# Attention scores in batches of four steps, with score banks shared by later stages

## The chip, the cores and the metric

The kernel runs on one core of a Trainium2 chip. The metric is the device time of one execution in microseconds; the time before is the median of three runs.

## The reference

One transformer layer on x of shape 4 x 1024 x 256: a layer norm, then windowed attention and a mixture of experts, both added to x. What is computed, cut to its core:

```python
xn = _layernorm(x)
# attention: 16 heads of 16, windows of 64 that see themselves and the window before
scores = jnp.einsum('bhnqd,bhnkd->bhnqk', qb, k_kv) * scale
scores = jnp.where(_band_mask(nb), scores, NEG_INF)
attn = jax.nn.softmax(scores, axis=-1)
ob = jnp.einsum('bhnqk,bhnkd->bhnqd', attn, v_kv)
attention = merged(ob) @ w_out
# experts: 8, top 2, capacity 1024 rows each, hidden 1024
h = jax.nn.relu(jnp.einsum('ecm,emh->ech', disp, w1) + b1[:, None, :])
y = jnp.einsum('ech,ehm->ecm', h, w2) + b2[:, None, :]
out = x + attention + sum_of_gated(y)
```

`merged` and `sum_of_gated` stand for the reshape of the heads and for the gate-weighted sum over each token's two experts.

## The kernel before

After a norm phase and a routing phase, one layer phase does attention and experts together, as a software pipeline over 146 steps t. Attention has 128 steps: 8 units of 512 tokens, 16 steps each; a step handles one pair of heads over four query windows (softmax rows on 128 partitions, four blocks of 128 x 128). The expert products run 12 steps behind (LEAD), one 128-wide chunk of the hidden layer in a step. Every engine walks the same t in program order; the LAG numbers say how many steps after its scores a stage of attention runs. On TensorE a step is: first expert product, scores (on even t, for two steps), transposes of probabilities, value products (every fourth step), second expert product, and an item (a q, k, v, x-transpose, output or gather product, which goes through the bank psA). All eight PSUM banks are in use: two for scores, one each for transposed probabilities, value products and items, three for the experts.

Of the kernel before, what the change touches and what calls it, by code (L numbers as in the profile page):

```python
# [19 lines left out]
P = 128  # L20
# [6 lines left out]
HC = H // P  # L27
# [540 lines left out]
def layer_phase(nc, m, x, xn_dram, w1, w2, b2, out):  # L568
# [12 lines left out]
    LEAD = 12  # L581
    LAG_N, LAG_T, LAG_V, LAG_O, LAG_H, LAG_Y = 2, 3, 4, 5, 6, 2
    LAST = LEAD + MT + LAG_Y + 3
    PR, PTR, HR = 4, 8, 3
    ITEM_AT = {0: ("x", 0), 3: ("x", 1), 4: ("q", 0), 5: ("k", 0), 6: ("o", 0), 7: ("o", 1), 8: ("q", 1), 11: ("k", 1),
               12: ("v", 0), 13: ("v", 1)}

    ctx = ExitStack()
    with ctx:
# [30 lines left out]
        psS = [ps("a_psS0"), ps("a_psS1")]  # L620
        psP, psO, psA = ps("a_psP"), ps("a_psO"), ps("a_psA")
# [22 lines left out]
        def item_at(t):  # L644

            mm = t - LEAD
            for k, back in ((0, 3), (1, 2)):
                if (mm + back) % HC == 0 and 0 <= (mm + back) // HC < HALVES:
                    return "t", k, (mm + back) // HC
            u, s = t // STEPS, t % STEPS  # L650
            if s not in ITEM_AT:
                return None
            kind, j = ITEM_AT[s]
            u = u - 1 if kind == "o" else u + 1
            return (kind, j, u) if 0 <= u < UNITS else None

        order = [item_at(t) for t in range(LAST + 1)]
        n_of = {item: n for n, item in enumerate(i for i in order if i)}
        x_of = {item: n for n, item in enumerate(i for i in order if i and i[0] == "x")}
        last_chunk = lambda mm: mm % HC == HC - 1  # L660
# [27 lines left out]
        @block.sync  # L688
        def _(sp):
            def load_w1(n):  # L690
                e, c = divmod(n, HC)
                sp.dma_start(raw1[:, n % RAW, :, :], w1v[:, e * KD:(e + 1) * KD, c * P:(c + 1) * P]).then_inc(raw1_in[n % RAW], 16)

            def load_w2(n):
                sp.dma_start(raw2[:, n % RAW, :], w2v[:, n, :]).then_inc(raw2_in[n % RAW], 16)

            def load_b2(e):
                sp.dma_start(b2b[:, e % 2, :], b2[e:e + 1, :].broadcast_to([P, D])).then_inc(b2_in[e % 2], 16)

            sp.sem_inc(shift_in, 16)  # L700
            sp.dma_start(xnr[:, :, :], xnv[:, UT:2 * UT, :]).then_inc(xn_in, 16)
            for r in range(RAW):
                sp.sem_inc(raw2_in[r], 16)
                load_w1(HC + r)
            for e in range(2):
                load_b2(e)
            sp.dma_start(flat, x.rearrange("b l d -> (b l) d")).then_inc(base_in, 16)

            for t in range(LAST + 1):
                mm, u, s = t - LEAD, t // STEPS, t % STEPS  # L710
                if s == 0 and u + 1 < UNITS:
                    if u:

                        sp.wait_ge(item_free, n_of["k", 1, u] + 1)
                        sp.wait_ge(s_done, u * STEPS)
                    sp.dma_start(kT[(u + 1) % 2][:, :, 0:WIN], kT[u % 2][:, :, UL:UL + WIN]).then_inc(halo_in, 16)
                if s == 4 and u + 2 < UNITS:
                    sp.wait_ge(item_done, n_of["x", 1, u + 1] + 1)
                    sp.dma_start(xnr[:, :, :], xnv[:, (u + 2) * UT:(u + 3) * UT, :]).then_inc(xn_in, 16)
                if s == 15 and u + 1 < UNITS:  # L720
                    sp.wait_ge(item_free, n_of["v", 1, u + 1] + 1)
                    new, old = (u + 1) % 2, u % 2
                    sp.dma_start(vs[new][0:WIN, 0:1, :], va[old][WIN:P, UT - 1:UT, :]).then_inc(shift_in, 16)
                    sp.dma_start(vs[new][0:WIN, 1:UT, :], va[new][WIN:P, 0:UT - 1, :]).then_inc(shift_in, 16)
                    sp.dma_start(vs[new][WIN:P, :, :], va[new][0:WIN, :, :]).then_inc(shift_in, 16)
                done = w1_chunk(mm - 1)
                if done and done[0] * HC + done[1] + RAW < E * HC:
                    n = done[0] * HC + done[1]
                    sp.wait_ge(w1l_done, n - HC + 1)
                    load_w1(n + RAW)  # L730
                done = w2_chunk(mm - 1)
                if done and done[0] * HC + done[1] + RAW < E * HC:
                    n = done[0] * HC + done[1]
                    sp.wait_ge(w2l_done, n + 1)
                    load_w2(n + RAW)
                if mm > 0 and mm % (2 * HC) == 2 and 2 <= mm // (2 * HC) + 1 < E:
                    e = mm // (2 * HC) + 1
                    sp.wait_ge(pre_done, UT * (2 * (e - 2) + 2))
                    load_b2(e)
            for j in range(UT):  # L740
                sp.wait_ge(row_out[j], 16 * HALVES)
            sp.wait_ge(sum_out, 16 * UNITS)

        @block.gpsimd
        def _(pool):
# [9 lines left out]
            def gather_old(H, j):  # L755
                at = H * UT + j
                pool.wait_ge(base_in, 16)
                if H:
                    for i in range(UT):
                        pool.wait_ge(row_out[i], 16 * H)  # L760
                if H:
                    pool.wait_ge(sum_out, 16 * ((H + 1) // 2))
                pool.indirect_dma_start(ys[:, j, :], None, flat,  # L763
                                        bass.IndirectOffsetOnAxis(ap=m.token_of[:, at:at + 1], axis=0)).then_inc(old_in[j], 16)
# [7 lines left out]
            for t in range(LAST + 1):  # L772
# [18 lines left out]
                if i == 5 and t % STEPS == 9 and 0 <= t // STEPS - 1 < UNITS:  # L791
                    u = t // STEPS - 1
# [19 lines left out]
        def _(act):  # L812
            for t in range(LAST + 1):
                mm, a = t - LEAD, t - 1
                if 0 <= a < AT:
# [5 lines left out]
                    ins.then_inc(exp_done, 1)  # L821
                item = order[t - 1] if t else None
# [30 lines left out]
                G = group_at(t, LAG_O)  # L853
                if G is not None:
                    act.wait_ge(pv_done, G + 1)
                    if G >= 2:
                        act.wait_ge(o_low, G - 1)
                    act.activation(of[:, G % 2, :, :], group_out[:, :, 0, :], ACT.Copy, scale=parity[:, 0:1]).then_inc(o_even, 1)
                G = group_at(t, LAG_H)
                if G is not None:  # L860
                    act.wait_ge(o_free, G + 1)
                    if G >= STEPS // GRP and G % (STEPS // GRP) == 0:
                        act.wait_ge(item_done, n_of["o", 1, G // (STEPS // GRP) - 1] + 1)
# [9 lines left out]
        def _(dve):  # L873
            for t in range(LAST + 1):
# [14 lines left out]
                if item and item[0] not in "qv":  # L889
# [14 lines left out]
                    else:  # L904
                        dve.wait_ge(item_done, n_of[item] + 1)
                        if u and j == 0:
                            dve.wait_ge(sum_out, 16 * u)
                        dve.tensor_copy(res[:, 2 * j:2 * j + 2, :], psA[:, :].rearrange("p (n d) -> p n d", n=2))\
                            .then_inc(item_free, 1)
                if a < AT:  # L910
# [3 lines left out]
                    dve.wait_ge(s_done, a + 1)  # L914
                    for j in range(BLK):
                        band = 1 if u % 2 == 0 and s // GRP % 2 == 0 and j == 0 else 0
                        dve.tensor_tensor_reduce(  # L917
                            out=pr[:, a % PR, j, :], in0=psS[a % 2][:, j * P:(j + 1) * P], in1=m.mask[:, band, :],
# [7 lines left out]
                if 0 <= a < AT:  # L926
# [3 lines left out]
                    dve.tensor_copy(pT[:, a % PTR, :, :].rearrange("p c q -> p (c q)"), psP[:, :]).then_inc(pT_done, 1)  # L930
                G = group_at(t, LAG_O)
                if G is not None:
                    dve.wait_ge(o_even, G + 1)
                    dve.scalar_tensor_tensor(of[:, G % 2, :, :], group_out[:, :, 1, :], parity[:, 1:2], of[:, G % 2, :, :],
                                             ALU.mult, ALU.add).then_inc(o_free, 1)
# [28 lines left out]
        def _(pe):  # L964
# [28 lines left out]
            def item_product(item):  # L993
                kind, j, u = item
                if n_of[item]:
                    pe.wait_ge(item_free, n_of[item])
                if kind in "tx":
# [22 lines left out]
            def scores(t):  # L1020
                u, s = t // STEPS, t % STEPS
                if s == 0 and u:
                    pe.wait_ge(item_free, n_of["k", 1, u] + 1)
                    pe.wait_ge(halo_in, 16 * u)
                if t:
                    pe.wait_ge(max_done, t * BLK)
                mt, half = s // (2 * GRP), s // GRP % 2
                for j in range(BLK):
                    blk = half * BLK + j
                    for i in range(2):  # L1030
                        c = (s + i) % GRP
                        rows = slice(32 * c, 32 * c + 32)
                        ins = pe.matmul(psS[i][:, j * P:(j + 1) * P],  # L1033
                                        qz[u % 2][rows, mt, blk, :, :].rearrange("p s t -> p (s t)"),
                                        kT[u % 2][rows, mt, blk * WIN:blk * WIN + 2 * WIN], start=True, stop=True)
                        if j == BLK - 1:
                            ins.then_inc(s_done, 1)

            def turned(a):
                pe.wait_ge(norm_done, a + 1)  # L1040
                if a:
                    pe.wait_ge(pT_done, a)
                for j in range(BLK):
                    ins = pe.transpose(psP[:, j * P:(j + 1) * P], pr[:, a % PR, j, :], m.eye[:, :])  # L1044
                ins.then_inc(t_done, 1)

            def values(G):
# [5 lines left out]
                if G:  # L1053
                    pe.wait_ge(o_free, G)
# [9 lines left out]
            for t in range(LAST + 1):  # L1064
# [3 lines left out]
                if t % 2 == 0 and t < AT:  # L1068
                    scores(t)
                if 0 <= t - LAG_T < AT:  # L1070
                    turned(t - LAG_T)
# [5 lines left out]
                if order[t]:  # L1077
                    item_product(order[t])
# [58 lines left out]
```

## Time and profile before

| What | Value |
|---|---|
| time, median of 3 runs | 742.15 us (740.62 to 743.34) |
| profiled execution's own time | 742.92 us |
| its span in the trace | 741.1 us |
| TensorE matmul busy | 687.9 us (93%) |
| TensorE weight load busy | 591.2 us (80%) |
| VectorE busy | 519.6 us (70%) |
| ScalarE busy | 486.1 us (66%) |
| GpSimd busy | 498.1 us (67%) |
| mean granted TensorE clock | 0.965 |

Busy times are of one execution. PE is TensorE's matmul side, PEld its weight loads, DVE is VectorE, ACT ScalarE and POOL GpSimd. A float32 matmul of the scores or the value products shows as two records in the trace. Starts of neighbouring records say more of the rate than durations do, because matmuls overlap. The chain of waits walks back from the last instruction and says which engine held the end up.

### The profile page before, as it was taken

What the parts mean: (1) busy time and instruction counts of PE and PEld (TensorE: products, weight loads), DVE (VectorE), ACT (ScalarE), POOL (GpSimd) and SP (SyncE); (2) the same over time, 40 slices, a digit from 0 to 9 for tenths busy, and PEclk for the clock granted to TensorE, in tenths of its full rate; (3) what the DMA queues carried; (4) which work ended last, traced back from release to release, by engine and by line L of the source; (5) the groups of instructions that cost most, each with busy time, mean ns of one, the idle gap of its engine ahead of it and who ended that gap; (6) DMA issues with size and microseconds to landing.
All of it is one profiled execution on the core that took longest, in us unless ns stands there. A gap on an engine that the chain in (4) does not pass through costs nothing.

```text
span 741.1 us, 17527 instructions
## 1 busy us (share of the span) xinstructions
PE 687.9 (93%) x5816; PEld 591.2 (80%) x5817; DVE 519.6 (70%) x1949; ACT 486.1 (66%) x1570; POOL 498.1 (67%) x835
## 2 busy tenths in 40 slices
PE   5655889999999999999999999999999999999984
PEld 3344668888888888888888888888888888887873
DVE  7984676676878677766877687867776777678432
ACT  4654777767677667766776777676776677586421
POOL 4543766857877577767685777757777777678324
PEclk7987699999999999999999999999999999999998
DMA  9825712314422323233331433333322432142021
GB/s 308 262 43 139 247 41 66 96 52 93 117 82 89 80 81 113 81 68 105 104 96 58 93 105 87 88 75 86 110 60 59 104 111 67 59 93 67 29 58 59
DMA packets 60331, 70.97 MB, mean 96 GB/s; under 512 B 12323, under 2 KB 52516, under 8 KB 60176
## 3 DMA queue, kind: packets, MB, share of 16 engines
q1 hardware_dynamic: 46448, 39.99, 18.2%
q0 software_dynamic: 13440, 29.81, 15.6%
q8 instruction: 47, 0.77, 0.4%
q14 instruction: 44, 0.36, 0.2%
q10 hardware_dynamic: 352, 0.04, 0.0%
HBM read 48.28 MB, written 21.23 MB: 94 GB/s over the span
## 4 chain that ended last, share of the span: by engine, by line
PE 75%; POOL 5%; issue 4%; DMA 3%; DVE 1%; ACT 1%; POOLq 0%; DVEq 0%; ACTq 0%; SPq 0%
PE m_psF L50 21%; PE a_psA L50 10%; PE a_psS L1033 9%; PE a_psP L1044 8%; PE m_psY L988 8%; PE m_psY L989 7%; PE m_psY L990 7%; PE a_psO L1060 4%; PE a_psA L1004 3%; POOL a_p L779 2%; DMA out<-a_res 2%; POOL out L769 1%; POOL m_y L763 1%; DMA a_xnr<-xn_scratch 1%; DVE m_y L960 0%
## 5 line engine op out<-in xcount | busy, mean ns | idle before, releaser
L779 POOL TENSOR_SCALAR a_p<-a_p,a_rsum 128x128 f32<-128x128 f32 x512 | 235.4, 501 | 86.3 <-DVE a_rsum L924 85.5
L819 ACT ACTIVATE a_p<-a_p,a_nmax 128x128 f32<-128x128 f32 x512 | 199.5, 396 | 26.5 <-DVE a_nmax L917 26.4
L849 ACT ACTIVATE m_hf<-m_psF,b1T 128x512 f32<-128x512 f32 x128 | 88.0, 688 | 147.9 <-PE m_psF L50 145.5
L917 DVE CUSTOM_DVE_ANT_0 a_p<-a_psS,mask 128x128 f32<-128x128 f32 x512 | 117.5, 284 | 74.5 <-PE a_psS L1033 74.4
L988 PE MATMUL m_psY<-m_w2h,m_hh 128*128 128x256 f32 x512 | 154.7, 302 | 4.7 <-DVE m_y L881 4.7
L989 PE MATMUL m_psY<-m_w2l,m_hh 128*128 128x256 f32 x512 | 144.7, 283 | 0.0
L990 PE MATMUL m_psY<-m_w2h,m_hl 128*128 128x256 f32 x512 | 144.2, 282 | 0.0
L988 PEld LDWEIGHTS m_psY<-m_w2h,m_hh 128*128 128x128 f32 x512 | 96.9, 189 | 11.8 <-issue 11.5
L50 PE MATMUL m_psF<-m_xh,w1h 128*128 128x512 f32 x256 | 105.2, 411 | 0.0
L930 DVE COPY a_pT<-a_psP 128x512 f32<-128x512 f32 x128 | 85.4, 667 | 26.6 <-PE a_psP L1044 26.5
L769 POOL DMA_INDIRECT out<-m_y,row_of x64 | 64.5, 1007 | 58.7 <-DVE m_y L881 46.0
L50 PE MATMUL m_psF<-m_xh,w1l 128*128 128x512 f32 x256 | 101.1, 395 | 0.0
L50 PE MATMUL m_psF<-m_xl,w1h 128*128 128x512 f32 x256 | 101.1, 395 | 0.0
L886 DVE TENSOR_TENSOR m_hl<-m_hf,m_hh 128x512 fp32r<-128x512 f32 x128 | 91.9, 719 | 12.1 <-ACT m_hh L852 12.1
L819 ACT ACTIVATION_READ_ACCUMULATOR a_p<-a_p,a_nmax 128x1 f32 x512 | 99.1, 194 | 0.0
L989 PEld LDWEIGHTS m_psY<-m_w2l,m_hh 128*128 128x128 f32 x512 | 97.2, 190 | 0.3
L990 PEld LDWEIGHTS m_psY<-m_w2h,m_hl 128*128 128x128 f32 x512 | 97.3, 190 | 0.0
L763 POOL DMA_INDIRECT m_y<-out,token_of x64 | 65.8, 1028 | 45.0 <-DMA out<-a_res 31.2
L852 ACT ACTIVATE m_hh<-m_psF,b1T 128x512 fp32r<-128x512 f32 x128 | 87.2, 681 | 0.0
L1044 PE MATMUL a_psP<-eye,a_p 128*128 128x128 f32 x512 | 81.8, 283 | 3.0 <-DVE a_pT L930 2.2
L1044 PEld LDWEIGHTS a_psP<-eye,a_p 128*128 128x128 f32 x512 | 59.5, 143 | 20.6 <-issue 3.6
L752 POOL DMA_INDIRECT m_xg<-xn_scratch,token_of x64 | 63.8, 996 | 14.8 <-issue 14.7
(187 smaller groups left out, 1307.1 us busy)
## 6 DMA issues: line engine op xcount, KB each, us to landing
raw<-in_L_ffn_w SPq DMA_DIRECT2D x60, 128.0 KB, 2.4
m_raw<-in_L_ffn_w SPq DMA_DIRECT2D x56, 128.0 KB, 2.4
n_xin<-in_L_attn_x SPq DMA_DIRECT2D x8, 512.0 KB, 7.6
xn_scratch<-n_xn SPq DMA_DIRECT2D x8, 512.0 KB, 7.9
out<-a_res POOLq DMA_DIRECT2D x8, 512.0 KB, 5.9
a_xnr<-xn_scratch SPq DMA_DIRECT2D x7, 512.0 KB, 3.7
raw<-in_L_ffn_w SPq DMA_DIRECT2D x1, 1024.0 KB, 10.9
vs<-va SPq DMA_DIRECT2D x4, 256.0 KB, 4.3
```

What stands on the lines that cost most here:

```text
L50: last = pe.matmul(out, a, b, start=(n_start and i == 0), stop=(n_stop and i == n - 1))
L779: ins = pool.tensor_scalar(e, e, rsum[:, a % PR, j:j + 1], 0.0, ALU.mult, ALU.add)
L819: ins = act.activation(e, e, ACT.Exp, scale=-1.0, bias=nmax[:, a % PR, j:j + 1], accum_out=sums[:, a % PR, j:j + 1])
L849: act.activation(hf[:, mm % 2, :], psF[:, :], ACT.Relu, bias=bias)
L852: act.activation(hh[:, mm % HR, :], psF[:, :], ACT.Relu, bias=bias).then_inc(hh_done, 1)
L886: dve.tensor_tensor(hl[:, n % HR, :], hf[:, n % 2, :], hh[:, n % HR, :].bitcast(fp32), ALU.subtract)\
L917: dve.tensor_tensor_reduce(out=pr[:, a % PR, j, :], in0=psS[a % 2][:, j * P:(j + 1) * P], in1=m.mask[:, band, :], scale=-(DH ** -0.5), sca ...
L930: dve.tensor_copy(pT[:, a % PTR, :, :].rearrange("p c q -> p (c q)"), psP[:, :]).then_inc(pT_done, 1)
L988: pe.matmul(place, high[:, tok], w2h[:, c, :], start=(c == 0 and j % 2 == 0), stop=False, skip_group_check=True)
L989: pe.matmul(place, high[:, tok], w2l[:, c, :], start=False, stop=False, skip_group_check=True)
L990: last = pe.matmul(place, low[:, tok], w2h[:, c, :], start=False, stop=(c == HC - 1), skip_group_check=True)
L1044: ins = pe.transpose(psP[:, j * P:(j + 1) * P], pr[:, a % PR, j, :], m.eye[:, :])
```

## The change

The scores of four steps are issued as one batch on every fourth t. The four steps use the four 32-row groups of the array and write four banks. The banks for transposed probabilities and for value products are gone: transposed probabilities of a step go to the item bank (every fourth step) or to score bank 0 once that has been read, value products to score bank 1. LAG_V, LAG_O and LAG_H grow to 7, 8 and 9, LEAD to 13; the items move to other steps, the transfers for halo, xn rows and shifted values too, and the output transposition buffer is freed in two halves.

```diff
@@ -578,12 +578,17 @@
...
     MT = HALVES * HC
-    LEAD = 12
-    LAG_N, LAG_T, LAG_V, LAG_O, LAG_H, LAG_Y = 2, 3, 4, 5, 6, 2
+    LEAD = 13
+    LAG_N, LAG_T, LAG_V, LAG_O, LAG_H, LAG_Y = 2, 3, 7, 8, 9, 2
     LAST = LEAD + MT + LAG_Y + 3
     PR, PTR, HR = 4, 8, 3
-    ITEM_AT = {0: ("x", 0), 3: ("x", 1), 4: ("q", 0), 5: ("k", 0), 6: ("o", 0), 7: ("o", 1), 8: ("q", 1), 11: ("k", 1),
-               12: ("v", 0), 13: ("v", 1)}
+
+
+    ITEM_AT = {1: ("q", 1, 0), 5: ("k", 1, 0), 6: ("v", 0, 0), 7: ("v", 1, 0), 9: ("o", 0, -1), 13: ("o", 1, -1),
+               8: ("x", 0, 1), 12: ("x", 1, 1), 14: ("q", 0, 1), 15: ("k", 0, 1)}
+    TAIL = {AT + 8: ("o", 0, UNITS - 1), AT + 9: ("o", 1, UNITS - 1)}
+    SUM_AT = {(u + 2) * STEPS + 2: u for u in range(UNITS - 1)}
+    SUM_AT[AT + 10] = UNITS - 1
...
@@ -617,8 +622,12 @@
...
         res = sb("a_res", [P, UT, D], fp32)
-        psS = [ps("a_psS0"), ps("a_psS1")]
-        psP, psO, psA = ps("a_psP"), ps("a_psO"), ps("a_psA")
+        psS = [ps(f"a_psS{i}") for i in range(GRP)]
+        psA = ps("a_psA")
+
+
+        psP = [psA, psS[0], psS[0], psS[0]]
+        psO = psS[1]
...
@@ -647,16 +656,21 @@
...
                     return "t", k, (mm + back) // HC
+            if t in TAIL:
+                return TAIL[t]
             u, s = t // STEPS, t % STEPS
-            if s not in ITEM_AT:
+            if s not in ITEM_AT or t >= AT:
                 return None
-            kind, j = ITEM_AT[s]
-            u = u - 1 if kind == "o" else u + 1
-            return (kind, j, u) if 0 <= u < UNITS else None
+            kind, j, near = ITEM_AT[s]
+            u += near
+            return (kind, j, u) if (0 if kind == "o" else 1) <= u < UNITS else None
...
         n_of = {item: n for n, item in enumerate(i for i in order if i)}
+        items_before = lambda t: sum(1 for i in order[:t] if i)
+
         x_of = {item: n for n, item in enumerate(i for i in order if i and i[0] == "x")}
+        sums_before = lambda t: sum(1 for at in SUM_AT if at < t)
         last_chunk = lambda mm: mm % HC == HC - 1
...
@@ -708,18 +722,18 @@
...
                 mm, u, s = t - LEAD, t // STEPS, t % STEPS
-                if s == 0 and u + 1 < UNITS:
+                if s == 5 and u + 1 < UNITS:
                     if u:
                         sp.wait_ge(item_free, n_of["k", 1, u] + 1)
-                        sp.wait_ge(s_done, u * STEPS)
+                        sp.wait_ge(s_done, u * (STEPS // GRP))
                     sp.dma_start(kT[(u + 1) % 2][:, :, 0:WIN], kT[u % 2][:, :, UL:UL + WIN]).then_inc(halo_in, 16)
-                if s == 4 and u + 2 < UNITS:
+                if s == 12 and u + 2 < UNITS:
                     sp.wait_ge(item_done, n_of["x", 1, u + 1] + 1)
                     sp.dma_start(xnr[:, :, :], xnv[:, (u + 2) * UT:(u + 3) * UT, :]).then_inc(xn_in, 16)
-                if s == 15 and u + 1 < UNITS:
-                    sp.wait_ge(item_free, n_of["v", 1, u + 1] + 1)
-                    new, old = (u + 1) % 2, u % 2
+                if s == 8 and 0 < u < UNITS:
+                    sp.wait_ge(item_free, n_of["v", 1, u] + 1)
+                    new, old = u % 2, (u - 1) % 2
                     sp.dma_start(vs[new][0:WIN, 0:1, :], va[old][WIN:P, UT - 1:UT, :]).then_inc(shift_in, 16)
...
@@ -758,8 +772,8 @@
...
                         pool.wait_ge(row_out[i], 16 * H)
-                if H:
-                    pool.wait_ge(sum_out, 16 * ((H + 1) // 2))
+                if sums_before(LEAD + H * HC + 6):
+                    pool.wait_ge(sum_out, 16 * sums_before(LEAD + H * HC + 6))
                 pool.indirect_dma_start(ys[:, j, :], None, flat,
...
@@ -788,8 +802,8 @@
...
                         scatter(H, j)
-                if i == 5 and t % STEPS == 9 and 0 <= t // STEPS - 1 < UNITS:
-                    u = t // STEPS - 1
+                if t in SUM_AT:
+                    u = SUM_AT[t]
                     pool.wait_ge(item_free, n_of["o", 1, u] + 1)
...
@@ -819,6 +833,12 @@
...
                     ins.then_inc(exp_done, 1)
+                G = group_at(t, LAG_O)
+                if G is not None:
+                    act.wait_ge(pv_done, G + 1)
+                    if G >= 2:
+                        act.wait_ge(o_low, G - 1)
+                    act.activation(of[:, G % 2, :, :], group_out[:, :, 0, :], ACT.Copy, scale=parity[:, 0:1]).then_inc(o_even, 1)
                 item = order[t - 1] if t else None
...
@@ -850,17 +870,12 @@
...
                     act.activation(hh[:, mm % HR, :], psF[:, :], ACT.Relu, bias=bias).then_inc(hh_done, 1)
-                G = group_at(t, LAG_O)
-                if G is not None:
-                    act.wait_ge(pv_done, G + 1)
-                    if G >= 2:
-                        act.wait_ge(o_low, G - 1)
-                    act.activation(of[:, G % 2, :, :], group_out[:, :, 0, :], ACT.Copy, scale=parity[:, 0:1]).then_inc(o_even, 1)
                 G = group_at(t, LAG_H)
...
                     act.wait_ge(o_free, G + 1)
-                    if G >= STEPS // GRP and G % (STEPS // GRP) == 0:
-                        act.wait_ge(item_done, n_of["o", 1, G // (STEPS // GRP) - 1] + 1)
+                    if G >= STEPS // GRP and G % (STEPS // GRP) < 2:
+
+                        act.wait_ge(item_done, n_of["o", G % (STEPS // GRP), G // (STEPS // GRP) - 1] + 1)
                     act.activation(o_cols(oTh, G), of[:, G % 2, :, :], ACT.Copy).then_inc(o_high, 1)
...
@@ -907,15 +922,20 @@
...
                             .then_inc(item_free, 1)
+                G = group_at(t, LAG_O)
+                if G is not None:
+                    dve.wait_ge(o_even, G + 1)
+                    dve.scalar_tensor_tensor(of[:, G % 2, :, :], group_out[:, :, 1, :], parity[:, 1:2], of[:, G % 2, :, :],
+                                             ALU.mult, ALU.add).then_inc(o_free, 1)
                 if a < AT:
...
                         dve.wait_ge(t_done, a - PR + 1)
-                    dve.wait_ge(s_done, a + 1)
+                    dve.wait_ge(s_done, a // GRP + 1)
                     for j in range(BLK):
...
                         dve.tensor_tensor_reduce(
-                            out=pr[:, a % PR, j, :], in0=psS[a % 2][:, j * P:(j + 1) * P], in1=m.mask[:, band, :],
+                            out=pr[:, a % PR, j, :], in0=psS[a % GRP][:, j * P:(j + 1) * P], in1=m.mask[:, band, :],
                             scale=-(DH ** -0.5), scalar=BIG, op0=ALU.add, op1=ALU.min,
...
@@ -927,12 +947,7 @@
...
                         dve.wait_ge(pv_done, (a - PTR) // GRP + 1)
-                    dve.tensor_copy(pT[:, a % PTR, :, :].rearrange("p c q -> p (c q)"), psP[:, :]).then_inc(pT_done, 1)
-                G = group_at(t, LAG_O)
-                if G is not None:
-                    dve.wait_ge(o_even, G + 1)
-                    dve.scalar_tensor_tensor(of[:, G % 2, :, :], group_out[:, :, 1, :], parity[:, 1:2], of[:, G % 2, :, :],
-                                             ALU.mult, ALU.add).then_inc(o_free, 1)
+                    dve.tensor_copy(pT[:, a % PTR, :, :].rearrange("p c q -> p (c q)"), psP[t % GRP][:, :]).then_inc(pT_done, 1)
                 G = group_at(t, LAG_H)
...
@@ -990,10 +1005,14 @@
...
-            def item_product(item):
+            def item_product(item, t):
                 kind, j, u = item
...
+
+                turns = min(t - LAG_T + (1 if t % GRP == 0 else 0), AT)
+                if turns > 0:
+                    pe.wait_ge(pT_done, turns)
                 if kind in "tx":
...
@@ -1018,30 +1037,42 @@
...
                 u, s = t // STEPS, t % STEPS
-                if s == 0 and u:
-                    pe.wait_ge(item_free, n_of["k", 1, u] + 1)
-                    pe.wait_ge(halo_in, 16 * u)
+                mt, half = s // (2 * GRP), s // GRP % 2
+                if u and half == 0:
+                    pe.wait_ge(item_free, n_of["k", mt, u] + 1)
+                    if mt == 0:
+                        pe.wait_ge(halo_in, 16 * u)
                 if t:
...
                     pe.wait_ge(max_done, t * BLK)
-                mt, half = s // (2 * GRP), s // GRP % 2
+                    if t > LAG_T:
+                        pe.wait_ge(pT_done, t - LAG_T)
+                    if t >= LAG_O:
+                        pe.wait_ge(o_free, (t - LAG_O) // GRP + 1 if (t - LAG_O) % GRP == GRP - 1 else (t - LAG_O) // GRP)
                 for j in range(BLK):
                     blk = half * BLK + j
-                    for i in range(2):
-                        c = (s + i) % GRP
+                    for c in range(GRP):
                         rows = slice(32 * c, 32 * c + 32)
-                        ins = pe.matmul(psS[i][:, j * P:(j + 1) * P],
+                        ins = pe.matmul(psS[c][:, j * P:(j + 1) * P],
                                         qz[u % 2][rows, mt, blk, :, :].rearrange("p s t -> p (s t)"),
                                         kT[u % 2][rows, mt, blk * WIN:blk * WIN + 2 * WIN], start=True, stop=True)
-                        if j == BLK - 1:
-                            ins.then_inc(s_done, 1)
-
-            def turned(a):
+                ins.then_inc(s_done, 1)
+
+            def turned(t):
+                a = t - LAG_T
                 pe.wait_ge(norm_done, a + 1)
...
                     pe.wait_ge(pT_done, a)
+                if t % GRP == 0:
+                    if items_before(t):
+                        pe.wait_ge(item_free, items_before(t))
+                else:
+
+                    pe.wait_ge(max_done, min(t, AT) * BLK)
                 for j in range(BLK):
-                    ins = pe.transpose(psP[:, j * P:(j + 1) * P], pr[:, a % PR, j, :], m.eye[:, :])
+                    ins = pe.transpose(psP[t % GRP][:, j * P:(j + 1) * P], pr[:, a % PR, j, :], m.eye[:, :])
                 ins.then_inc(t_done, 1)
...
@@ -1050,8 +1081,8 @@
...
                 pe.wait_ge(pT_done, (G + 1) * GRP)
-                if G:
-                    pe.wait_ge(o_free, G)
+
+                pe.wait_ge(max_done, min(G * GRP + GRP - 1 + LAG_V, AT) * BLK)
                 for j in range(BLK):
...
@@ -1065,17 +1096,17 @@
...
                     first_product(mm)
-                if t % 2 == 0 and t < AT:
+                if t % GRP == 0 and t < AT:
                     scores(t)
                 if 0 <= t - LAG_T < AT:
-                    turned(t - LAG_T)
+                    turned(t)
                 G = group_at(t, LAG_V)
...
                 if order[t]:
-                    item_product(order[t])
+                    item_product(order[t], t)
...
```

## Rows read from the trace of the kernel before

**Rows 1.** Busy time by stretch: start:end, length, each engine, granted clock, DMA share, GB/s.

```profile
90.00:110.00 20.00, 16.66 (x178) 13.30 (x179) 14.93 (x76) 15.63 (x64) 14.11 (x34) 1.00 0.13 36
...
150.00:300.00 150.00, 150.00 (x1330) 130.63 (x1330) 110.88 (x431) 106.62 (x352) 107.89 (x179) 1.00 0.32 87
```

**Rows 2.** The chain of waits from 400 to 430 us: start, us, what.

```profile
400.10 1.01 PE a_psO L1060 x32
...
405.55 1.09 PE a_psS L1033 x16
406.64 0.59 PE a_psP L1044 x4
...
411.45 0.44 PE a_psP L1044 x4
```

**Rows 3.** Timeline: start, us, engine, line, op, what, count, idle before.

```profile
405.48 0.97 PEld L1033 LDWEIGHTS a_psS<-k,q 32*128 32x128 f32 x16 [0.37 <-issue]
...
405.59 0.69 ACT L849 ACTIVATE m_hf<-m_psF,b1T 128x512 f32<-128x512 f32 x1 [3.08 <-PE m_psF L50]
```

## The prediction

> From 110 us to about 600 us the matrix engine is the limit: it is busy for all 150 us of a 150 us stretch at a granted clock of 1.00, while the vector, scalar and pool engines are busy for about 110 [rows 1]. There a microsecond taken from it is a microsecond of the end.
>
> Scores of two steps cost it 1.09 us on the chain, and the transposes right behind them 0.59 instead of the 0.44 that they cost elsewhere, so a pair costs 1.24 us over its surroundings [rows 2]. The pair uses two of four row groups: 16 records 0.05 us apart. If four row groups run at once, 32 records take what 16 took, about 1.1 us; the value products, 32 records over four column groups, took 1.01 [rows 2]. Then each four steps save one pair, 1.24 us. Of 32 such batches three lie in the unsaturated start: 29 x 1.24 = 36 us. If instead the weight loads, each 128 columns wide, go one after the other at the 0.05 us seen between them (0.97 us for 16) [rows 3], 32 take about 1.9 us, and four steps save only about 0.4 us, some 12 us in all. The rows do not separate the two; I hold the first for somewhat likelier.
>
> Against it: one more attention step before the expert products begin. In that stretch the matrix engine is busy 16.7 of 20 us [rows 1], so the step costs 2 to 3 us. The shared banks add waits: transposes of every fourth step wait until the item of the step before is copied out, and items wait for probability copies. The scalar engine had idled 3.08 us for the products in such a step [rows 3], so most of this is hidden; I allow 0.2 us a batch, 6 us. The sum is 742 - 36 + 3 + 6 = 715 us.
>
> The strongest way to a slower end: loads are serial, and the copies that free the shared banks come 1.2 us late in each of 32 batches, giving 742 - 12 + 3 + 38 = 771 us.
>
> I predict 715 us, with 702 to 737 as the range; chances 0.87 faster, 0.07 within 0.5%, 0.06 slower.

## The result and the profile after

| What | Before | After |
|---|---|---|
| time, median | 741.14 us (5 runs, 740.13 to 743.34) | 711.56 us (5 runs, 706.50 to 712.31) |
| ratio, 95% interval | | 0.9584 (0.9547 to 0.9622) |
| profiled execution's own time | 742.92 us | 706.50 us |
| its span | 741.1 us | 704.7 us |
| TensorE matmul busy | 687.9 us | 647.6 us |
| VectorE busy | 519.6 us | 516.9 us |

The change makes the kernel faster by 29.6 us (4.0% by the two medians, 4.2% by the ratio above). The profile of after is of its fastest execution, 5.1 us below the median, and that of before lies 1.8 us above its median, so the two spans differ by more than the medians do: 36.4 us. The start of the run varies, as the experiments show.

Busy time by stretch after the change, columns as in [rows 1]:

```profile
67.00:90.00 23.00, 11.77 (x96) 8.79 (x96) 13.42 (x90) 15.11 (x74) 16.17 (x38) 0.56 0.79 265
90.00:110.00 20.00, 14.13 (x150) 10.91 (x151) 15.14 (x71) 15.35 (x59) 13.61 (x27) 0.91 0.25 75
...
150.00:300.00 150.00, 150.00 (x1396) 131.84 (x1395) 115.19 (x447) 113.08 (x373) 118.26 (x193) 1.00 0.35 95
300.00:450.00 150.00, 150.00 (x1402) 132.19 (x1400) 115.05 (x453) 114.19 (x375) 118.54 (x193) 1.00 0.35 96
450.00:600.00 150.00, 149.86 (x1393) 131.58 (x1393) 115.27 (x453) 113.44 (x370) 118.04 (x190) 1.00 0.34 91
```

The matrix engine still shows no free time in the middle. The others do more in the same 150 us (vector 115 instead of 111, pool 118 instead of 108) because more steps fit in. The start, 67 to 110 us, is different: the matrix engine is busy 25.9 us of 43 there.

The chain of waits after, as in [rows 2]:

```profile
408.90 1.01 PE a_psS L1091 x32
...
418.96 1.10 PE a_psS L1058 x32
420.06 0.59 PE a_psA L1075 x4
...
423.46 0.44 PE a_psS L1075 x4
```

32 score records now take 1.10 us; in [rows 2], 16 took 1.09. The transposes behind a batch still take 0.15 us more than the others. The timeline after, as in [rows 3]:

```profile
418.88 0.98 PEld L1058 LDWEIGHTS a_psS<-a_k,a_q 32*128 32x128 f32 x32 [0.37 <-issue]
...
418.99 0.69 ACT L869 ACTIVATE m_hf<-m_psF,b1T 128x512 f32<-128x512 f32 x1 [1.53 <-PE m_psF L50]
```

32 weight loads fit into the 0.98 us that 16 needed, and the scalar engine's idle time ahead of such an activation was 1.53 us here instead of 3.08.

### The profile page after: what moved, and what is told of

It is laid out like the page before. It is cut to its first block, busy times and chain, and to the rows that moved or that the text cites. A ratio compares the mean times of both kernels' runs of the same rounds, so it can differ in the third digit from the quotient of the medians.

```text
span 704.7 us, 17620 instructions
## 1 busy us (share of the span) xinstructions
PE 647.6 (92%) x5816; PEld 560.1 (79%) x5817; DVE 516.9 (73%) x1949; ACT 486.1 (69%) x1570; POOL 507.7 (72%) x835
## 4 chain that ended last, share of the span: by engine, by line
PE 81%; issue 3%; DVE 2%; POOL 2%; DMA 2%; ACT 1%; POOLq 0%; DVEq 0%
PE m_psF L50 24%; PE a_psA L50 11%; PE m_psY L1003 9%; PE m_psY L1004 8%; PE m_psY L1005 8%; PE a_psS L1075 6%; PE a_psS L1058 5%; PE a_psS L1091 5%; PE a_psA L1023 3%; PE a_psA L1075 2%; ACT a_p L833 1%; DMA out<-a_res 1%; POOL out L783 1%; DVE m_y L896 0%; DVE a_p L937 0%
## 5 line engine op out<-in xcount | busy, mean ns | idle before, releaser
L793 POOL TENSOR_SCALAR a_p<-a_p,a_rsum 128x128 f32<-128x128 f32 x512 | 250.1, 524 | 65.4 <-DVE a_rsum L944 63.9
L1003 PEld LDWEIGHTS m_psY<-m_w2h,m_hh 128*128 128x128 f32 x512 | 96.4, 188 | 8.0 <-issue 7.6
L777 POOL DMA_INDIRECT m_y<-out,token_of x64 | 63.5, 992 | 47.4 <-DMA out<-a_res 33.7
L1005 PEld LDWEIGHTS m_psY<-m_w2h,m_hl 128*128 128x128 f32 x512 | 96.4, 188 | 0.0
L950 DVE COPY a_pT<-a_psS 128x512 f32<-128x512 f32 x96 | 64.4, 671 | 21.2 <-PE a_psS L1075 21.2
L1075 PE MATMUL a_psS<-eye,a_p 128*128 128x128 f32 x384 | 60.1, 281 | 10.1 <-POOL a_p L793 5.9
L1075 PEld LDWEIGHTS a_psS<-eye,a_p 128*128 128x128 f32 x384 | 48.8, 145 | 24.1 <-POOL a_p L793 6.8
```

The costliest lines, as they stand in the source:

```text
L793: ins = pool.tensor_scalar(e, e, rsum[:, a % PR, j:j + 1], 0.0, ALU.mult, ALU.add)
L1003: pe.matmul(place, high[:, tok], w2h[:, c, :], start=(c == 0 and j % 2 == 0), stop=False, skip_group_check=True)
L1005: last = pe.matmul(place, low[:, tok], w2h[:, c, :], start=False, stop=(c == HC - 1), skip_group_check=True)
L1075: ins = pe.transpose(psP[t % GRP][:, j * P:(j + 1) * P], pr[:, a % PR, j, :], m.eye[:, :])
```

## The experiments

Each run was timed in rounds beside the kernel before on the same chip; a time of the kernel before that is told with a run is that of its rounds. From each profile I take three numbers: the start of the first expert product (the front), the distance to the start of the last one (the body), and the rest of the span (the tail).

### Row groups: the same batch in two other orders

```diff
-                for j in range(BLK):
-                    blk = half * BLK + j
-                    for c in range(GRP):
+                for j, c in [(j, h + i) for h in (0, 2) for j in range(BLK) for i in range(2)]:
+                        blk = half * BLK + j
```

> The changed kernel with its batch of 16 score matmuls in another order: row groups 0 and 1 for all four blocks, then 2 and 3. Batch size, banks, waits and lags stay. If the gain is four row groups running at once, a batch grows from 1.10 us by the 0.85 us that the second half then takes by itself, to about 1.95 us, and the kernel by 32 x 0.85 = 27 us, to about 738 us. If the gain came from fewer batches (half as many changes of the array's tiling) and not from running side by side, it stays at 711 us. If in the changed kernel the matrix engine no longer sets the pace, it grows by much less than its batches do.

Measured: 729.39 us (727.14 to 731.91), ratio to before 0.9844 (0.9805 to 0.9882).

```diff
-                for j in range(BLK):
-                    blk = half * BLK + j
-                    for c in range(GRP):
+                for j, c in [(j, c) for c in range(GRP) for j in range(BLK)]:
+                        blk = half * BLK + j
```

> The changed kernel with the batch ordered by row group: all four blocks of group 0, then of 1, 2 and 3, so that neighbouring matmuls share a row group. If the rate is set by each row group on its own, records come 0.107 us apart as in the transposes, a batch takes 32 x 0.107 + 0.25 = 3.7 us and the kernel 32 x 2.6 = 82 us more, about 793 us. If a common limit (the weight loads) sets it and not the row groups, the order changes nothing: 711 us.

Measured: 767.35 us (766.92 to 768.96), ratio 1.0359 (1.0323 to 1.0395). Here is the weight-load engine's timeline of one batch, first in the order by two groups, then in the order by one:

```profile
414.69 1.53 PEld L1057 LDWEIGHTS a_psS<-k,q 32*128 32x128 f32 x32 [0.37 <-issue]
```

```profile
418.51 2.63 PEld L1057 LDWEIGHTS a_psS<-k,q 32*128 32x128 f32 x32 [0.36 <-issue]
```

The same 32 records take 0.98, 1.53 or 2.63 us with four, two or one row group as neighbours. So row groups do run side by side, and weight loads 128 columns wide are not a serial limit at the 0.05 us seen before.

How they do it shows in slices of 0.02 us. The columns are slice, length, busy time of the matrix engine with the number of score records that run in the slice (each for 0.27 us or more), granted clock, DMA share, GB/s. First the changed kernel, then the order by one group:

```profile
419.08:419.10 0.02, 0.02 (x4) 1.00 0.33 102
419.12:419.14 0.02, 0.02 (x8) 1.00 0.28 102
419.22:419.24 0.02, 0.02 (x12) 1.00 0.33 103
```

```profile
418.70:418.72 0.02, 0.02 (x1) 1.00 0.00 0
418.72:418.74 0.02, 0.02 (x2) 1.00 0.00 0
418.80:418.82 0.02, 0.02 (x2) 1.00 1.18 410
418.82:418.84 0.02, 0.02 (x3) 1.00 1.17 410
```

In the changed kernel four records start together, one in each row group, and the next four about 0.11 us later (0.21 between the first four and the second); I call that a round. With one group as neighbour one record starts every 0.11 us. So a row group takes a record every 0.11 us (the 0.107 us expected) in every order, and the rate grows in full with the row groups at work. The 0.05 us a record in the kernel before was the mean of pairs that start together. A batch of the changed kernel is 8 rounds, as a pair of the kernel before was. In the other two orders one set of groups overlaps the next: read record by record, the next set starts 0.55 us after the one before it, when three of its eight rounds are still to come. The profile doesn't name the row group of a record; this is read from the spacing of the starts. That overlap is what my two sizes lacked (0.85 and 2.6 us a batch where 0.55 and 1.65 came): 8 more rounds less 3 are 0.56 us, and 24 less 9 are 1.67.

The bodies bear this out: 585.1 us with four groups, 601.3 and 633.8 us with two and one, so 0.58 and 1.74 us for each of the 28 batches in it. The fronts grew too, from 101.8 to 108.4 and 114.1 us, with the granted clock at 0.50 to 0.59 until 110 us. So that the medians came 17.8 and 55.8 us above the changed kernel, near the 18 and 53 us of 32 longer batches, is in part chance: the profiles grew by 22.8 and 60.9 us.

One thing these runs can't tell apart: each row group here writes a score bank of its own, so records that are neighbours in one row group are also neighbours in one bank. The value products do run four at a time into a single bank (32 records in the 1.01 us above), but there each column group writes partitions of its own.

The Trainium skill, in "TensorEngine Tiling (Array Packing)", section Key Properties, says that different tiles can do weight loads and matmuls in parallel; these three runs agree. In "TensorE: Matmul & The Clock Gate", section "Wait — 56ns, not 53.3ns?", it says that starts of matmuls never come closer than about 25 ns. The trace does not agree for records in different row groups: the four of a round start 7 ns apart, and the slices above have all four within 0.06 us. The mean over the rounds, 0.028 us a record, lies just above the figure.

### Batches: the same batch cut in two

```diff
-                    for c in range(GRP):
+                    for c in (two, two + 1):
...
-                ins.then_inc(s_done, 1)
+                if two:
+                    ins.then_inc(s_done, 1)
...
-                    scores(t)
+                    scores(t, 0)
                 if 0 <= t - LAG_T < AT:
                     turned(t)
+                if t % GRP == 0 and t < AT:
+                    scores(t, 2)
```

> The changed kernel with each batch cut in two: the matmuls of row groups 0 and 1 where the batch was, those of groups 2 and 3 behind the transposes of the step. Everything else stays. A pair cost 1.24 us over its surroundings in the kernel before, 1.09 for itself and 0.15 for the transposes behind it; the batch of four costs 1.25. If that is the whole account of the change, the cut puts back 29 x 1.23 = 36 us, to about 746 us. If the fixed part of a batch is small, it costs about what the other order of one batch did, 18 us, to 729 us.

Measured: 759.77 us (759.39 to 760.52), ratio 1.0254 (1.022 to 1.0289); slower than the kernel before. The chain of waits through one such step:

```profile
414.58 1.09 PE a_psS L1058 x16
415.67 0.59 PE a_psA L1076 x4
416.26 1.09 PE a_psS L1058 x16
417.35 0.32 PE m_psY L1003
...
418.97 0.24 issue
```

Batch, transposes and the first expert matmul behind them take 1.09 + 0.59 + 1.09 + 0.32 = 3.09 us, where the changed kernel takes 1.10 + 0.59 + 0.12 = 1.81. That is 1.28 us a batch. Each half of two row groups takes 8 rounds, so 8 rounds of 0.11 us, 0.89 us, are added. The remaining 0.4 us is coming a second time into the small tiles and out of them: 0.20 in the second half beyond its rounds (1.09 less 0.89) and 0.20 in the expert matmul behind it (0.32 instead of 0.12). Put beside the order by two groups, which keeps one batch and adds 0.55 us, the cut adds 0.73 us more; 0.33 of that is the overlap of three rounds that two separate halves can't have. 28 batches give 36 us of the body's 40.9 (626.0 against 585.1); matrix idle time, about 1 us in each 150 us, is most of the rest. The front grew by 13.0 us, from 101.8 to 114.8; there the granted clock was 0.51 to 0.59 until 110 us. So the first theory held for the body, and the start, which neither theory priced, added the rest (13.0 us in these two profiles, 10.9 against the second profile of the changed kernel, told below).

The Trainium skill, in "TensorEngine Tiling (Array Packing)", section Key Properties, says that a change of tiling mode drains the engine. The 0.37 us of idle weight-load time ahead of every batch (0.04 to 0.05 us between the loads of the first expert products) agrees with it.

### Lead: one step more before, one less after

In the kernel before:

```diff
-    LEAD = 12
+    LEAD = 13
-    ITEM_AT = {0: ("x", 0), 3: ("x", 1), 4: ("q", 0), 5: ("k", 0), 6: ("o", 0), 7: ("o", 1), 8: ("q", 1), 11: ("k", 1),
+    ITEM_AT = {0: ("x", 0), 1: ("x", 1), 4: ("q", 0), 5: ("k", 0), 6: ("o", 0), 7: ("o", 1), 8: ("q", 1), 9: ("k", 1),
-                if i == 5 and t % STEPS == 9 and 0 <= t // STEPS - 1 < UNITS:
+                if i == 4 and t % STEPS == 9 and 0 <= t // STEPS - 1 < UNITS:
```

> The kernel before with a lead of 13 steps alone (two items move to free steps, the sums keep their step). If the added step costs 2 to 3 us, as forecast, it takes about 744.5 us; if the start has room to spare, 742 us.

Measured: 738.91 us (738.07 to 740.82) beside 741.93, ratio 0.9961 (0.9942 to 0.9981). A little faster, against both expectations. In the profiles the front ends at 107.0 us instead of 104.6, and the body shrinks from 620.3 to 614.8, with 6.2 us less matrix work in it: the step's work is in a place where the matrix engine had time.

In the changed kernel:

```diff
-    LEAD = 13
+    LEAD = 12
-    ITEM_AT = {1: ("q", 1, 0), 5: ("k", 1, 0), 6: ("v", 0, 0), 7: ("v", 1, 0), 9: ("o", 0, -1), 13: ("o", 1, -1),
+    ITEM_AT = {3: ("q", 1, 0), 5: ("k", 1, 0), 6: ("v", 0, 0), 7: ("v", 1, 0), 11: ("o", 0, -1), 13: ("o", 1, -1),
-    SUM_AT = {(u + 2) * STEPS + 2: u for u in range(UNITS - 1)}
-    SUM_AT[AT + 10] = UNITS - 1
+    SUM_AT = {(u + 2) * STEPS + 1: u for u in range(UNITS - 1)}
+    SUM_AT[AT + 9] = UNITS - 1
```

> The changed kernel with the expert products 12 steps behind attention again and not 13; two items (q of the second half, first output item) move to steps 3 and 11 since their places fall to the gathered rows, and the sums one step earlier. If the added step of lead costs 2 to 3 us, as forecast, it takes about 709 us; if the lead is free, since items had been moved out of the start, 711 us.

Measured: 709.75 us (708.13 to 710.28), ratio 0.9579 (0.9551 to 0.9606). The front ends at 96.4 us, 5.4 earlier, but the body grows to 589.1 and the tail from 17.8 to 20.8 us. This doesn't tell the two theories apart, as the intervals overlap with that of the changed kernel.

### The changed kernel again

> The changed kernel, unaltered, once more on this chip. Its profiled execution took 706.5 us where its other runs took 711 to 712. If a start at a lower granted clock accounts for that, a profile near 711 us shows the first expert product 4 to 6 us later than the 101.8 us of the first profile and the same 585 us from there to the last one.

Measured: 709.46 us (706.86 to 713.11), ratio 0.9568 (0.9534 to 0.9602). Its profile has a span of 708.2 us, 3.5 above the first. The front ends at 103.9 us (2.1 later), the body is 586.5 us (1.4 longer), the tail the same 17.8 us. In the stretch that follows, the clock is the column 0.55 (it was 0.91 in the first profile):

```profile
67.00:90.00 23.00, 12.66 (x96) 9.52 (x96) 12.99 (x87) 15.06 (x73) 16.04 (x38) 0.50 0.82 266
90.00:110.00 20.00, 15.42 (x107) 11.88 (x108) 13.72 (x69) 11.96 (x48) 11.80 (x26) 0.55 0.22 64
```

From 67 to 108 us this execution ran at the lower level of the clock, 1.2 GHz, so that the first 4 us of this body did too, with single expert matmuls of up to 0.78 us; in the first profile none was over 0.50. That can account for the longer body as well as for the later front. I had expected the front 4 to 6 us later and the body unchanged. Over all eleven executions of the changed kernel the time goes with the mean granted clock: at 0.964 and 0.965 it took 706.5 to 708.2 us, at 0.955 to 0.959 708.9 to 711.6, at 0.949 712.0 to 713.1.

### Filling the start

```diff
+                if 1 <= t < LEAD - 1:
+                    for _ in range(FILL):
+                        pe.matmul(psF[:, :], m.wqkv_h[:, 0, 0:P], m.wqkv_h[:, 0, 0:512], start=True, stop=True)
```

> The changed kernel with six unused matmuls of 512 columns in each step from 1 to 11, into the expert bank that is free there: work added to the start, nothing taken away. If the idle matrix engine at a granted clock of 0.56 is what stretches the start (scores at 2.12 us instead of 1.10), the clock rises and the kernel gets no slower or some us faster, about 708 us. If the start is bound by the softmax chain and transfers alone, the extra 1.4 us a step comes on top wherever it is not hidden, 711 to 720 us.

Measured: 707.14 us (705.85 to 707.52), ratio 0.953 (0.9499 to 0.9561). No slower, though 66 matmuls were added. The changed kernel's start, with its ordinary work, first; then the filled one:

```profile
72.75 2.09 PE L1058 MATMUL a_psS<-k,q 32*128 32x128 f32 x32 [1.10 <-DVE a_pT L950]
```

```profile
74.21 1.17 PE L1058 MATMUL a_psS<-k,q 32*128 32x128 f32 x32 [0.18 <-DVE a_pT L950]
```

The batch ran at full rate and the granted clock was 1.00 from 67 to 110 us, yet the front ended at 102.2 us, within the range of the two profiles without fill. Beside the fastest execution the work at half rate cost nothing that shows; that it was hidden behind the softmax chain is argued, not shown. The intervals of the two ratios overlap. But all five filled executions lie between 705.9 and 707.5 us, at a mean granted clock of 0.977 to 0.982, and nine of the eleven unfilled ones took more, up to 713.1. So the fill probably takes away the slow starts, some 2 to 4 us by the medians, and gives nothing beyond the best of the unfilled ones.

### Slack of the copies that free the banks

```diff
+                    if a:
+                        dve.wait_ge(x_done, a)
+                    dve.tensor_copy(spare[:, :], psP[t % GRP][:, :]).then_inc(x_done, 1)
                     dve.tensor_copy(pT[:, a % PTR, :, :].rearrange("p c q -> p (c q)"), psP[t % GRP][:, :]).then_inc(pT_done, 1)
```

> The changed kernel with one more vector copy of 128 x 512 (0.67 us) in each of the 128 attention steps, from the same bank as the probability copy and ahead of it, into a spare tile. It lengthens just the copies that free the shared banks. Vector time goes from 115 to about 137 us of 150. If the waits on shared banks have slack, as a matrix engine busy 149.86 us of 150 suggests, the kernel takes under 4 us more, up to 715 us. If those copies stand close behind the matrix engine, it takes 10 to 40 us more.

Measured: 724.14 us (722.6 to 724.82), ratio 0.9773 (0.9739 to 0.9806): 12.6 us more, for about 70 us of vector time. The stretch by engine, and then the chain of waits behind a batch:

```profile
150.00:300.00 150.00, 147.90 (x1382) 129.60 (x1381) 131.22 (x473) 111.85 (x366) 115.45 (x186) 1.00 0.34 93
```

```profile
414.04 0.58 DVE a_spare L953
414.61 0.60 DVE a_pT L954
415.21 0.33 DVE a_oTl L958
415.55 0.51 DVE m_w2l L970
416.06 0.59 DVE m_hl L902
```

The matrix engine loses 2.1 us of 150 and the vector engine is on the chain; 5.7 us of the matrix engine's idle time from 150 to 600 us stand in 12 places ahead of the transposes of x rows, which go into the bank that such a copy frees. In the profiles the body grew by 10.9 us and the front by 6.7. So the second theory came nearer: in the changed kernel no such wait shows (149.86 of 150 busy), which means slack, but less than one more copy a step. The added copy also raises the vector engine's load from 115 to 131 us of 150, and this run doesn't tell a late bank from a vector engine that falls behind in some steps.

### Starting the experts earlier

With LEAD = 5, all items keep their steps. The first gathers go ahead of the loop:

```diff
-    LEAD = 13
+    LEAD = 5
...
+            for j in range(UT):
+                gather(0, j)
             for t in range(LAST + 1):
```

> The changed kernel with the expert products 5 steps behind attention and not 13; the first four gathers are issued ahead of the loop. From 67 to 110 us the matrix engine is busy 25.9 of 43 us at a granted clock of 0.56 to 0.91: if that start is idle time that expert products can fill, about 10 us go, to some 700 us. If the start is bound by the vector, scalar and pool engines' softmax chain, to which the expert steps add 2.1 us of scalar and vector work a step, or by transfers, it stays within 3 us of 711 us; the end may grow, since then attention ends last.

Measured: 707.09 us (705.67 to 709.90), ratio 0.9551 (0.9522 to 0.9581). Little gained. The waits from 66 to 95 us name the cause (us in total, times, longest):

```profile
PEld a_psA L1025 <- DMA m_xg<-xn_scratch,token_of: 20.0, 4, 10.8
PE a_psA L1025 <- DMA m_xg<-xn_scratch,token_of: 18.9, 4, 10.5
```

The gathered rows shared the DMA engines (0.80 busy from 67 to 90 us) with the 4 MB copy of x to the output. Held back:

```diff
+            for j in range(UT):
+                sp.wait_ge(xg_in[j], 16)
             sp.dma_start(flat, x.rearrange("b l d -> (b l) d")).then_inc(base_in, 16)
```

> The changed kernel with a lead of 5 and early gathers, and with the 4 MB copy of x to the output held back until the first gathered rows have landed. With lead 5 alone the matrix engine idled 18.9 us for those rows, which share the DMA engines with that copy. If the copy is what delays them, the first expert product starts about 10 us earlier than at 93.1 us and the kernel takes about 698 us; if the gathers are slow by themselves, it stays at 707 us.

Measured: 696.02 us (694.98 to 699.10), ratio 0.9394 (0.9365 to 0.9424), faster than both kernels. The front ends at 81.6 us instead of 93.1; the wait shrank to this:

```profile
PE a_psA L1027 <- DMA m_xg<-xn_scratch,token_of: 6.7, 4, 4.9
```

The held copy alone, in the changed kernel with lead 13 and early gathers:

> The changed kernel with its lead of 13, with the first four gathers ahead of the loop and the 4 MB copy of x held back until they have landed, as in the version with lead 5. That version took 696 us. If the held copy is a gain by itself (earlier x rows and gathers for the start), this one takes about 703 us; if it only frees the early start of the expert products that lead 5 allows, it stays at 709 to 711 us.

Measured: 711.50 us (708.15 to 712.16), ratio 0.9594 (0.9558 to 0.9631). So it is no gain by itself. It pays only where the lead is short enough for the gathered rows to be what the experts wait for.

Filling the remaining wait of the lead-5 version (the fill diff above with twelve matmuls in steps 1 to 3):

> The version with lead 5 and the held copy (696 us), with twelve unused matmuls of 512 columns in each of the steps 1 to 3, where the matrix engine waited 4.86 us for the first gathered rows and ran at a granted clock of 0.70 from 67 to 90 us. In the changed kernel such filling gave back 2 to 4 us. If the low clock costs this start too (scores at 2.09 us, first expert products at up to 0.58 us each), it takes 2 to 3 us less, about 693.5 us; if the fill gets in the way of the first gathered rows, it takes as much more, 698 us.

Measured: 697.69 us (694.83 to 698.27), ratio 0.9407 (0.9378 to 0.9436). No gain: the granted clock rose from 0.70 to 1.00 from 67 to 90 us, but the front ended at 81.5 us as before.

## Why the prediction came out right

The prediction was 715 us, within 702 to 737; the changed kernel took 711.6 us against 741.1.

The main cause: the kernel spends nearly all its time with the matrix engine as the limit, and the 32 score records of four steps, one batch over all four row groups of the array, now take it 1.10 us where two batches of 16 records over two row groups each took 2 x 1.09. With the batch cut in two again, and nothing else altered, the kernel took 759.8 us; with the batch left whole but ordered so that only two row groups are neighbours, 729.4 us.

- **The matrix engine sets the pace.** The prediction took each microsecond off it as a microsecond off the end. That held: from 150 to 600 us it was busy 449.86 of 450 us after the change, and with the batch left whole but only two row groups as neighbours, or one, a batch took 0.55 or 1.65 us longer and the stretch from the first expert product to the last 0.58 or 1.74 us for each of its 28 batches.
- **Four row groups at once, about 1.1 us a batch.** Forecast 1.1 as the likelier case, measured 1.10. Four records start together, one in each row group, every 0.11 us; before, two did. The rival, weight loads one after the other, would have needed 1.9 us; the 32 loads took 0.98.
- **1.24 us saved for each four steps, 36 us in all.** Cutting the batch put back 1.28 us. What the prediction didn't see is how it splits: 0.89 us is eight more rounds of starts at 0.11 us, and 0.4 us is one more entry into the small tiles and exit from them. So some 70% comes from four row groups at work instead of two, and the rest from half as many batches. From the first expert product to the last, the profile shortened by 35.2 us (620.3 to 585.1).
- **3 us for one more step of lead**, the steps by which the expert products run behind attention. Wrong in sign, as far as it could be tried. The kernel before with a lead of 13 alone took 738.9 us beside 741.9. The step's work moves to where the matrix engine has free time, and it takes more out of the saturated part (5.5 us in the profiles) than it adds to the start (2.4). In the changed kernel, a lead of 12 took 709.8 us, which its spread doesn't separate from 711.6.
- **6 us for waits on the shared banks.** Mis-sized: the matrix engine shows 0.14 us of idle time in 450 us. Records overlap by about 0.16 us, so shorter waits would not show, but the sum below leaves no room for 6 us of them. One more 0.67 us vector copy in each step, ahead of the one that frees the bank, cost 12.6 us, so these copies have slack, but not much.
- **A term that was missing.** The change moved four q and k products of the second unit out of the start and into the saturated part: 4 x 1.39 = 5.6 us. The kernel with the cut batch bears it out: it has nearly the score pairs of the kernel before, and took 5.7 us more from the first expert product to the last (626.0 against 620.3). The start, left with less matrix work (25.9 us busy of 43, where it was 32.9), ran at a lower granted clock, 0.56 to 0.91 after the change where it had been 0.63 to 1.00, and it did not end much sooner: the first expert product came at 101.8 and 103.9 us in two profiles, against 104.6.

For the 36.4 us between the profiled spans: 35.2 come from the stretch between the first and the last expert product, 2.8 from the start, less 1.6 at the end. In that stretch, 58 pairs fewer at 1.24 and 28 batches more at 1.25 give 36.9, matrix idle time that fell from 5.5 to 2.9 gives 2.6, and the moved products take back 5.6, one group of value products more about 1.2. That makes about 33 us. In the kernel before, the matrix engine also worked for 3.2 us from 635.5 us on at a granted clock of 0.50, which cost it about 1.6 us by my estimate, half of that time; after the change no such stretch lies there. The last 1 us is open. The medians differ by 29.6 us and not by 36.4 because the profile before was 1.8 us above its median and that after 5.1 us below. The executions of the changed kernel spread over 6 us with their granted clock: 706.5 us at a mean of 0.964, up to 713.1 at 0.949. Filling the start with unused matmuls raised the clock there to 1.00 and gave 705.9 to 707.5 us in all five executions.

So 715 us was close to 711.6 partly because errors cancelled: 9 us of cost were counted that did not come, and 5.6 us of moved work, together with a start that did not shorten, were not counted.

## What to carry to other kernels

Where small matmuls stand between large ones on a saturated matrix engine, count two prices apart: coming into and out of the small tiles (about 0.4 us here), and the rounds, 0.11 us each, in which every row group at work takes one record. Issue as many as the banks allow in one go, and order them so that neighbours differ in row group; the order alone was worth 56 us here (711.6 against 767.4 us; between the profiles 48.7 us lie in the saturated part and 12.3 in the start). When such a change moves other work, look where it lands: the same product is free in a start that waits and costs its full time in the saturated part. The largest further gain was at the start. Beginning the experts 5 steps behind attention instead of 13 and holding back a bulk copy until the first gathers had landed gave 696.0 us, while the held copy with the long lead gave nothing (711.5 us) and the short lead without it 2 to 4 us (707.1).

## What the hardware showed that I had not expected

- A row group took a score record (32 rows by 128 columns) every 0.11 us whatever the order, and four row groups started four records 7 ns apart: four times the rate of one. Where the order goes from one row group to the next, the next one starts 0.55 us after the one before it, so that three of eight rounds overlap. That is why a batch ordered by single groups took 2.7 times as long (2.63 against 0.98 us of weight loads) and not four times.
- A second batch a few transposes later cost about 0.4 us besides its eight rounds: 0.20 in the batch, 0.20 in the first large matmul behind it (0.32 instead of 0.12).
- The granted clock of the start can be raised to 1.00 by unused matmuls. In the version whose expert products run 5 steps behind attention that gave no gain (697.7 against 696.0 us); in the changed kernel it seems to take away only the slow starts (705.9 to 707.5 us, where executions without it took 706.5 to 713.1).
